# Group sums of the heads' outputs moved into the last unit of each batch, for two of three query chunks

**Profiler page.** One profiled execution on the slowest core, in us unless ns is written; L12 is line 12 of the kernel. 1 busy time (PEld: TensorE's weight loads), 2 busy tenths in 40 slices (PEclk: granted clock), 3 DMA queues, 4 the chain that ended last, 5 costly groups with the idle time before them and its releaser, 6 DMA issues. The chain is left out here.

```text
span 4337.2 us, 93487 instructions
## 1 busy us (share of the span) xinstructions
PE 3871.6 (89%) x32414; PEld 2271.8 (52%) x32415; DVE 2721.4 (63%) x4793; ACT 1983.5 (46%) x3497; POOL 767.2 (18%) x826
## 2 busy tenths in 40 slices
PE   2899999999999899999999999999999999640698
PEld 1455545554555455555555455545554555430597
DVE  3666666666666666666666666666666666570244
ACT  1355545554555455544555455545554555210354
POOL 1111111111111111111111111111111111127444
PEclk8799999999999999999999999999999999855799
DMA  3011101111111111101110111111110000455321
GB/s 122 22 35 36 32 24 34 36 32 30 34 39 32 28 34 36 34 22 33 34 36 22 33 34 36 32 31 34 36 32 20 22 27 18 138 189 178 93 83 51
DMA packets 163875, 203.49 MB, mean 47 GB/s; under 512 B 35152, under 2 KB 125903, under 8 KB 162396
## 3 DMA queue, kind: packets, MB, share of 16 engines
q1 hardware_dynamic: 153612, 170.18, 13.4%
q0 software_dynamic: 9808, 27.37, 1.7%
HBM read 127.44 MB, written 85.46 MB: 49 GB/s over the span
## 5 line engine op out<-in xcount | busy, mean ns | idle before, releaser
L920 ACT ACTIVATE pt<-score 128x512 f32<-128x512 f32 x2304 | 1365.9, 597 | 1299.6 <-PE score L588 1280.6
L588 PE MATMUL score<-xh,kt 128*128 128x512 f16 (+9 forms) x7552 | 1829.8, 298 | 33.3 <-DMA xh<-nmh 28.2
L984 DVE TENSOR_REDUCE part_max<-pre 128x1 f32<-128x512 f32 x2304 | 1523.2, 688 | 379.5 <-PE pre L651 292.2
L588 PE MATMUL score<-xl,kt 128*128 128x512 f16 (+9 forms) x3776 | 1110.5, 296 | 0.0
L588 PEld LDWEIGHTS score<-xh,kt 128*128 128x128 f16 x7552 | 714.7, 97 | 463.5 <-DMA xh<-nmh 69.8
L651 PE MATMUL pre<-kt,xh 126*128 126x512 f16 (+10 forms) x4288 | 869.4, 284 | 21.6 <-ACT xh L878 11.4
L651 PEld LDWEIGHTS pre<-kt,xh 126*128 126x128 f16 (+1 forms) x4288 | 368.0, 106 | 417.6 <-DVE part_max L984 160.2
L598 PE MATMUL o_bank<-pt,vo 128*32 128x512 f32 x4608 | 534.2, 596 | 0.0
L1093 POOL TENSOR_TENSOR dgl<-dt,dgh 128x387 f16<-128x387 f32 x256 | 229.4, 896 | 1441.6 <-ACT dgh L882 1441.6
L1090 POOL TENSOR_TENSOR af<-ta,tb 128x512 f32<-128x512 f32 x192 | 243.0, 1267 | 1351.8 <-DVE tb L961 1323.9
L588 PEld LDWEIGHTS score<-xl,kt 128*128 128x128 f16 x3776 | 370.1, 98 | 206.6 <-issue 39.6
(11 more groups left out here) (227 smaller groups left out, 3805.4 us busy)
## 6 DMA issues: line engine op xcount, KB each, us to landing
kt<-k_parts SPq DMA_DIRECT2D x192, 96.0 KB, 3.0
routed_rows<-in_blank SPq DMA_DIRECT2D x64, 225.8 KB, 3.1
ex_rows<-routed_rows SPq DMA_DIRECT2D x56, 258.0 KB, 2.8
vo<-v_rows SPq DMA_DIRECT2D x64, 192.0 KB, 2.4
v_rows<-valsc SPq DMA_DIRECT2D x21, 512.0 KB
q<-q_parts SPq DMA_DIRECT2D x64, 96.0 KB, 2.0
xh<-q_parts SPq DMA_DIRECT2D x128, 48.0 KB, 2.9
xl<-q_parts SPq DMA_DIRECT2D x128, 48.0 KB, 2.3
```

The costliest lines, as they stand in the source:

```text
L588: ins = pe.matmul(out[:, x - lo:y - lo], w, r, start=(i == 0), stop=(i == len(passes) - 1))
L920: act.activation(pt[:, TC * (m // TC % TURNS) + m % TC, :], score[m % 3][:, :], ACT.Exp).then_inc(s_exp, 1)
L984: dve.tensor_reduce(part_max[:, n:n + 1], pre[PLACE[n] % 2][:, :], AX.X, ALU.max).then_inc(s_max, 1)
```

**Starting point.**

| what | value |
|---|---|
| median of 3 runs | 4337.15 us |
| profiled execution, its own time | 4338.93 us |
| its span in the trace | 4337.2 us |
| TensorE (PE) matmul busy | 3871.6 us, 89% |
| VectorE (DVE) busy | 2721.4 us, 63% |
| ScalarE (ACT) busy | 1983.5 us, 46% |
| GpSimd (POOL) busy | 767.2 us, 18% |
| VectorE maxima `part_max` (L984) | 2304 of 688 ns |
| GpSimd addition, 128x512 f32 (L1090) | 192 of 1267 ns |

**Reference program.**

```python
x = _layernorm(h)                       # and a second norm inside
q, k, v = ...                           # (B, S, H, dh) = (8, 1536, 8, 16)
content = jnp.einsum('bshd,bthd->bhst', q + u_bias, k)
pos_score = rel_shift(jnp.einsum('bshd,thd->bhst', q + v_bias, pos))
attn = jax.nn.softmax((content + pos_score) / jnp.sqrt(D), axis=-1)
ctx = jnp.einsum('bhst,bthd->bshd', attn, v).reshape(B, S, D)
h = h + ctx @ Wo.T + bo
h = h + ffn(_layernorm(h))              # top-2 routing over 8 experts
```

**Change tried.** In the last unit of each batch the group sums of chunk 0 are put at step 18 (`C0`) and of chunk 1 at step 28 (`C1`), each after that chunk's `EV`. Their reciprocals are split into two halves of 256 columns, put among VectorE's other steps (`CD`, `CE`); the products are on GpSimd. Only chunk 2 is left in `batch_end`. The unrolled last unit has the same steps, without the preparing ones.

```diff
--- before.py
+++ after.py
@@ -458,7 +458,8 @@
 PLAN_TEXT = {21: "LA0", 24: "LB0", 27: "LD0", 29: "LE0"}
 PLAN_IMAGE = {17: "EX0", 19: "EE0", **PLAN_TEXT}
 PLAN_PARTS = {13: "EZ0", 17: "EQ0", 19: "EK0", 21: "EW0"}
-UNIT_PLANS = (PLAN_IMAGE, PLAN_PARTS, PLAN_IMAGE, PLAN_PARTS, PLAN_TEXT, PLAN_PARTS, {}, {})
+PLAN_CONTEXT = {18: "C0", 21: "CD0", 22: "CE0", 28: "C1", 30: "CD1", 31: "CE1"}
+UNIT_PLANS = (PLAN_IMAGE, PLAN_PARTS, PLAN_IMAGE, PLAN_PARTS, PLAN_TEXT, PLAN_PARTS, {}, PLAN_CONTEXT)
 
 
 def unit_order(extra):
@@ -476,7 +477,7 @@
 
     def __init__(self, order):
         banks = {"R": (0, 1), "X": (0, 1), "GUARD": (0,), "EX": (0,), "EE": (1,), "EZ": (0,), "EQ": (0,), "EK": (1,),
-                 "EW": (0,)}
+                 "EW": (0,), "C": (0, 1)}
         self.order = order
         uses = [(kind, n) for kind, n in order if kind in banks or kind == "M"]
         taken = [set((n % 2,) if kind == "M" else banks[kind]) for kind, n in uses]
@@ -499,11 +500,12 @@
 PLACE = {m: i for i, m in enumerate(MAXIMA)}
 BARE = UnitPlan(unit_order({}))
 FIRST = UnitPlan([(kind, n) for kind, n in BARE.order if kind not in ("S", "PV", "EV")])
-LAST = UnitPlan([(kind, n) for kind, n in BARE.order if kind in ("S", "PV", "EV")])
+LAST = UnitPlan([(kind, n) for kind, n in unit_order(PLAN_CONTEXT) if kind in ("S", "PV", "EV", "C", "CD", "CE")])
 AHEAD = [UnitPlan(unit_order(extra)) for extra in UNIT_PLANS]
 NEEDS_A = reached(lambda m: min(NC - 1, (m // NC + 1) * P // CH))
 NEEDS_DG = reached(lambda m: m // NC // 3 if m % NC == m // NC // TC else -1)
-SHARED_B = sum(plan.size for plan in AHEAD) + NC
+SHARED_B = sum(plan.size for plan in AHEAD) + 1
+LINKS_CX = 3 * NC
 LINKS_PREP = 2 * 4
 LOADS = 8
 TURNS = 3
@@ -666,7 +668,7 @@
                         at = eng.snap(b + once)
                         for n in range(2 * part, 2 * part + 2):
                             unit(at, n, AHEAD, True, 2)
-                batch_end(b, b * SHARED_B + FIRST.size + SHARED_B - NC)
+                batch_end(b, b * SHARED_B + FIRST.size + SHARED_B - 1)
             plans = [BARE] * (NH - 1) + [LAST]
             for n in range(NH):
                 unit(B - 1, n, plans, False, NH - 1 - n)
@@ -839,27 +841,30 @@
                                             start=True, stop=True)
                         ins.then_inc(s_shared, 1)
 
+                def context(b, k, u, read):
+
+                    pe.wait_ge(s_evac, u * NC + k + 2)
+                    pe.wait_ge(s_sread, read)
+                    for what in (1, 0):
+                        for par in range(2):
+                            for hh in range(NH // 2):
+                                ins = pe.matmul(shared[what][VW * hh:VW * (hh + 1), :], pick[:, what, par, :],
+                                                osb[:, 2 * hh + par, k * CH:(k + 1) * CH], start=(par == 0),
+                                                stop=(par == 1), tile_position=(0, VW * hh))
+                        ins.then_inc(s_sums if what else s_shared, 1)
+
                 for kind, n in FIRST.order:
                     step(kind, n, None, None, 0, 0, 1, FIRST, 0, None)
 
                 def body(b, n, p, u, q, v, loads, use, links, plan, c, ahead, after):
                     for kind, m in plan.order:
-                        step(kind, m, p, u, q, v, loads, plan, use, c)
+                        if kind == "C":
+                            context(b, m, u, use + plan.read["C", m] + 1)
+                        else:
+                            step(kind, m, p, u, q, v, loads, plan, use, c)
 
                 def batch_end(b, use):
-
-                    pe.wait_ge(s_evac, (b + 1) * (NH * NC) + 1)
-                    pe.wait_ge(s_sread, use + 1)
-                    for k in range(NC):
-                        for what in (1, 0):
-                            if k:
-                                pe.wait_ge(s_copied, b * (2 * NC) + 2 * k - what)
-                            for par in range(2):
-                                for hh in range(NH // 2):
-                                    ins = pe.matmul(shared[what][VW * hh:VW * (hh + 1), :], pick[:, what, par, :],
-                                                    osb[:, 2 * hh + par, k * CH:(k + 1) * CH], start=(par == 0),
-                                                    stop=(par == 1), tile_position=(0, VW * hh))
-                            ins.then_inc(s_sums if what else s_shared, 1)
+                    context(b, NC - 1, b * NH + NH - 1, use + 1)
 
                 turns(pe, body, batch_end)
 
@@ -905,11 +910,24 @@
                 for kind, n in FIRST.order:
                     leading(kind, n, 0, 0, FIRST, 0)
 
+                def context(b, k, count):
+
+                    if k == 0:
+                        act.wait_ge(s_cxfree, b + 1)
+                    else:
+                        act.wait_ge(s_cx, b * LINKS_CX + 3 * k)
+                    act.wait_ge(s_sums, b * NC + k + 1)
+                    act.activation(sums[:, :], shared[1][:, :], ACT.Identity).then_inc(s_copied, 1)
+                    act.wait_ge(s_shared, count)
+                    act.activation(cx[:, k * CH:(k + 1) * CH], shared[0][:, :], ACT.Identity).then_inc(s_copied, 1)
+
                 def body(b, n, p, u, q, v, loads, use, links, plan, c, ahead, after):
                     for kind, m in plan.order:
                         leading(kind, m, q, v, plan, use)
                         if kind in ("LE", "EZ", "EQ", "EK"):
                             tokens(kind, plan, use, c)
+                        elif kind == "C":
+                            context(b, m, use + plan.nth["C", m] + 1)
                         elif kind == "EV":
                             act.wait_ge(s_pv, u * GROUPS + 3 * m + 3 + TURNS)
                             act.activation(osb[:, n, m * CH:(m + 1) * CH], o_bank[:, :], ACT.Identity).then_inc(s_evac, 1)
@@ -921,18 +939,9 @@
                                            ACT.Exp).then_inc(s_exp, 1)
 
                 def batch_end(b, use):
-
-                    act.wait_ge(s_cxfree, b + 1)
-                    for k in range(NC):
-                        cols = slice(k * CH, (k + 1) * CH)
-                        act.wait_ge(s_sums, b * NC + k + 1)
-                        if k:
-                            act.wait_ge(s_cx, b * (2 * NC) + 2 * k)
-                        act.activation(sums[:, :], shared[1][:, :], ACT.Identity).then_inc(s_copied, 1)
-                        act.wait_ge(s_shared, use + k + 1)
-                        act.activation(cx[:, cols], shared[0][:, :], ACT.Identity).then_inc(s_copied, 1)
+                    context(b, NC - 1, use + 1)
                     act.wait_ge(s_copied, (b + 1) * (2 * NC))
-                    act.sem_inc(s_sread, NC)
+                    act.sem_inc(s_sread, 1)
 
                 turns(act, body, batch_end)
 
@@ -1057,6 +1066,10 @@
                     step(ch, kind, n, 0, 0, FIRST, 0, slice(0, 1))
                 assert ch.n == LINKS_PREP
 
+                def inverse(half):
+                    cols = slice(half * (CH // 2), (half + 1) * (CH // 2))
+                    dve.reciprocal(sums[:, cols], sums[:, cols]).then_inc(s_cx, 1)
+
                 def body(b, n, p, u, q, v, loads, use, links, plan, c, ahead, after):
                     ch = Chain(dve, s_vchain, links)
                     norms = Chain(dve, s_ln, c * LINKS_LN)
@@ -1066,17 +1079,20 @@
                             norm(norms, kind, n // 2, c)
                         elif kind in ("EX", "EE", "EZ", "EQ", "EK", "EW"):
                             part(kind, b, n // 2, plan, use, c)
+                        elif kind == "CD":
+                            dve.wait_ge(s_copied, b * (2 * NC) + 2 * m + 2)
+                            dve.sem_inc(s_sread, 1)
+                            inverse(0)
+                        elif kind == "CE":
+                            inverse(1)
                         else:
                             step(ch, kind, m, q, v, plan, use, slice(head, head + 1))
                     assert norms.n in (0, LINKS_LN)
 
                 def batch_end(b, use):
-                    for k in range(NC):
-                        cols = slice(k * CH, (k + 1) * CH)
-                        dve.wait_ge(s_copied, b * (2 * NC) + 2 * k + 2)
-                        dve.reciprocal(sums[:, :], sums[:, :]).then_inc(s_cx, 1)
-                        dve.wait_ge(s_cx, b * (2 * NC) + 2 * k + 1)
-                        dve.tensor_tensor(cx[:, cols], cx[:, cols], sums[:, :], ALU.mult).then_inc(s_cx, 1)
+                    dve.wait_ge(s_copied, (b + 1) * (2 * NC))
+                    inverse(0)
+                    inverse(1)
 
                 turns(dve, body, batch_end)
 
@@ -1095,6 +1111,11 @@
 
                 for kind, n in FIRST.order:
                     step(kind, n, 0, 0, FIRST, 0)
+                def scaled(b, k):
+                    cols = slice(k * CH, (k + 1) * CH)
```

(8 more changed lines are left out.)

**Effect.** Run time stayed within half a per cent, up by 0.43%.

The kernel became slower: 4357.7 us (median of 6 runs, 4353.24 to 4359.0), beside 4338.91 us for the kernel before (6 runs, 4336.89 to 4340.85). The ratio is 1.0043 with a 95% interval of 1.0032 to 1.0055, that is 18.8 us more. The profiled executions have spans of 4356.6 and 4337.2 us, 19.4 us apart, so the two traces show the whole difference.

The account below looks back on a forecast made before the run. TensorE was taken to bound the attention. Seven batches at +1.4 us each (some 10 us) and -2.3 us for the last batch made together +7 us: 4344 us, range 4325 to 4362.

Parts of the forecast that it names:

- the gain at the batch end: At each batch end, with one chunk left, VectorE's work on the next batch starts about 11.5 us earlier.
- the moved matmuls: Group sums of two chunks, now in a unit where TensorE has no gaps, give back 7.1 us per batch.
- the banks of the maxima run out: In the last unit, reciprocals between maxima with two banks: TensorE waits about 2.5 and 2.8 us, 5.3 us per batch.
- the way to a faster time: Waits inside the unit mostly absorbed, TensorE's clock stays up: 4 us per batch less, 4315 us; chance of faster 0.25.
- GpSimd's wait for its store: With GpSimd's product, it may delay GpSimd's first addition by 0.5 us per batch.
- The last batch: No maxima in its last unit: its end shrinks by 9.4 us for 7.1 us of matmuls, so -2.3 us.
- the chances: For the whole kernel's time: faster 0.25, within 0.2% 0.37, slower 0.38.

**Why the forecast of a small loss was right, and what it missed.**

**The main cause.** The reciprocals of the two moved chunks stand between VectorE's maxima in a unit where TensorE has no slack (busy for 26.28 of 26.95 us of it before). Each half takes 1.74 us, the maxima come as close as 0.87 us apart and there are only two banks for their products, so TensorE waits (1.81, 1.23 and 0.93 us in the first batch) and in six of seven batches its granted clock then drops for some microseconds. Together that costs 6.75 us per batch, some 47 us in seven. Leaving out only those reciprocals gave 4309.74 us where the changed kernel takes 4357.7; keeping them but placing them where VectorE stands idle gave 4315.08 us. So the same idea, with the reciprocals elsewhere, is 25 us faster than the kernel before (4339.95 us beside these runs), not 19 us slower.

**Right: the gain at the batch end is mostly given back by the moved matmuls.** The prediction took 11.5 us off each batch end and gave 7.1 us back for two group sums in a full unit. Measured: 12.65 us and 7.43 us. The first was sized too small because VectorE's gap before its first step of the next batch was taken as unchanged; in the first batch it shrank from 2.50 us to 1.25 us. Why it shrank is not shown.

**Right: the banks of the maxima run out.** 5.3 us of waits per batch were forecast by following the step list. The stretch from the third mask step of the last unit to its last copy of head outputs took 26.95 us before. With the group sums and the reciprocals in it, it takes 39.28 us at full clock, and with the group sums alone 34.38 us, so the waits cost 4.90 us. The trace lists 4.2 us of that as waits for the maxima ((36.6 - 7.2) / 7). The average idle time of VectorE (63% busy in the kernel before) said nothing of this: the idle time lies elsewhere, 4.03 us of it right beside the second group sums. The Trainium skill ("Perfetto Trace Analysis", Optimizing Scalar/DVE Operations) says that where VectorE isn't saturated but causes bubbles on another engine, breaking up its instructions may let the work be done sooner. No run here shows what the split alone is worth, as whole reciprocals at the same places were not tried; with halves there, waits of up to 1.81 us remained, and moving the halves to an idle stretch removed them.

**Missed: the clock in the unit.** The prediction priced no loss of clock there, and looked for a change of clock only in the kernel's favour, as the way to a faster time. There it did rise: from that last copy to the second batch's first steps it was granted 0.87 before and 1.00 now. In the unit the stretch from the third mask step took 39.28 us in the one batch with a granted clock of 1.00 and up to 42.59 us at 0.92, on average 1.85 us lost per batch. With the reciprocals moved out of the way the clock was 1.00 and the stretch 34.38 us in all seven batches. The Trainium skill ("Perfetto Trace Analysis", Matmul Optimizations) says that the matmul engine scales its power with its utilization, so that matmuls should run back to back. This trace shows the clock and not the power; the granted clocks agree with the advice, 1.00 in all seven batches without the waits and 0.92 to 0.96 in six of seven with them, though one batch with the same waits kept 1.00.

**Too small: GpSimd's wait for its store.** 0.5 us per batch was forecast. In the first batch end GpSimd's first addition of the next batch started 3.89 us after its inputs (610.88 to 614.77 us), where it had been 1.73 us before (607.33 to 609.06 us), and TensorE waited 2.33 us for it, where it had not waited at all. The store now goes out 0.92 us after VectorE's first step of the next batch begins (610.40 and 609.48 us); before, it went out 1.67 us ahead of it (604.25 and 605.92 us). With ScalarE waiting for the store in GpSimd's place, later, the stretch from VectorE's first step of the next batch to the first low half (`xl`) that it makes fell from 7.45 to 5.22 us and the kernel to 4335.74 us. The net growth of that stretch against the kernel before is less, 0.89 us, as the kernel before lost part of it to a lower clock (granted 0.64 from 607.3 to 613.0 us). The rest of the batch grew by 0.40 us, no more than single batches differ (395.1 to 396.8 us in the changed kernel), and no cause is shown for it.

**The sum.** Forecast per batch: -11.5 + 7.1 + 5.3 + 0.5 = +1.4 us. Measured: -12.65 + 7.43 + 4.90 + 1.85 + 0.89 + 0.40 = +2.82 us. Here 4.90 us are the waits, 1.85 us the clock, 0.89 us the first steps with the store, and 0.40 us the rest. Seven batches make +19.3 us instead of +10 us. The last batch gave back 2.1 us where 2.3 us were forecast. So the mechanism was right and the size too small: 4344 us forecast with a range of 4325 to 4362 us, 4357.7 us measured. The largest miss is the clock, 13 us in seven batches at no price in the forecast.

Part of the hit is luck. The batch end gave 1.15 us more per batch than forecast, 8 us in seven batches, and hid more than half of the missing clock; without that the time would have been near 4366 us, beyond the range. And the chances hardly separated the sides (0.38 for slower, 0.37 for within 0.2%): the forecast of +7 us is itself 0.16%, the measured loss 0.43%.

**What to carry to other kernels.**

Work moved into a stretch with a saturated engine can cost twice, as here: the engine's own part of it in full (7.43 us for the group sums), and whatever it delays on the engines that free that engine's buffers (4.90 us, and 1.85 us of lower clock). Look in that stretch for a gap of the second engine that is as long as the piece (here 4 us beside the other chunk's matmuls, and at the end of the unit) and put the piece there, with one more buffer if need be: that brought the kernel from 4357.7 to 4315.08 us. Average busy shares don't show such a gap. When a later chain is shortened, look at what stands next on the other engines, here a wait for a store in front of the next batch's first addition.

**What the runs showed of the hardware that was not expected.**

Waits of 1.81, 1.23 and 0.93 us, some 17 and 2 us apart, were followed by matmuls at half rate for about 3 us in the first batch, while the narrow float32 group sums (3.64 us without a wait) left the granted clock at 1.00 in the last unit of all seven batches when the reciprocals stood elsewhere. The same waits in the second batch (1.80, 1.23, 0.93 us) left the clock at 1.00. In the third batch the half rate set in with the matmul right behind the 1.80 us wait (granted 0.69 from 1480.6 to 1486.0 us), and in the fourth there were two such dips, one behind the first wait (0.71 from 1934.2 to 1940.0 us) and one behind the last (0.72 from 1955.3 to 1961.0 us). So with equal waits the clock fell behind the first of them in one batch, behind the last in another and behind none in a third, and the stretch lost between nothing and 3.3 us.

A reciprocal of 128x512 float32 on VectorE takes 3.35 us, the product of the same shape 0.69 us; two halves together take 3.37 us, so cutting it costs next to nothing.
